# Two buffers instead of one for the residual tile and the output tile at a block's end

### Which function is being tuned?

```python
def _act_quant(x):
    scale = 127.0 / jnp.clip(jnp.max(jnp.abs(x), axis=-1, keepdims=True), 1e-05)
    xq = jnp.clip(jnp.round(x * scale), -128.0, 127.0) / scale
    return x + jax.lax.stop_gradient(xq - x)
def _bitlinear(x, w):
    return jnp.einsum('bsi,oi->bso', _act_quant(x), _weight_quant(w))
...
x = x + attention(_layernorm(x))          # written to x1_scr
h = silu(_bitlinear(n, w_gate)) * _bitlinear(n, w_up)   # n = _layernorm(x); h is written to h_scr
x = x + _bitlinear(h, w_down)             # the last stage
```

### What does the change do?

`x1t` and `ot` each get a second buffer, chosen by the slice's parity, with a scheduler name of its own; the tile of the stage in SBUF grows by 2048 floats a partition.

```diff
-            nc.sbuf_tensor("afG", [128, 22656], F32) as afG,
+            nc.sbuf_tensor("afG", [128, 24704], F32) as afG,
...
-            X1T, OUT = 16384, 17408
-            ROWW, RMH, RROW = 18432, 18560, 20608
+            X1T, OUT = 16384, 18432
+            ROWW, RMH, RROW = 20480, 20608, 22656
...
                 for sl in range(4):
                     tok0 = tb2 * 512 + sl * 128
-                    x1t = afG[:, X1T:X1T + 1024]
+                    sp = sl % 2
+                    x1t = afG[:, X1T + sp * 1024:X1T + (sp + 1) * 1024]
                     S.dma("sync", x1t, x1_scr.ap()[tok0:tok0 + 128, :],
-                          ("x1t", "x1s"), ("x1t",))
+                          (f"x1t{sp}", "x1s"), (f"x1t{sp}",))
...
-                    ot = afG[:, OUT:OUT + 1024]
+                    ot = afG[:, OUT + sp * 1024:OUT + (sp + 1) * 1024]
...
-                             reads=(f"pb{b2}", "x1t"), writes=("ot",))
+                             reads=(f"pb{b2}", f"x1t{sp}"), writes=(f"ot{sp}",))
                     S.dma("scalar", y_h.ap()[tok0:tok0 + 128, :], ot,
-                          ("ot",), ("ys",))
+                          (f"ot{sp}",), ("ys",))
```

### What did one profiled run look like?

How to read it: one execution, slowest core, us unless ns; L and a number is a source line. 1 busy time by engine, 2 the same in 40 slices (tenths; PEclk the granted TensorE clock), 3 DMA queues, 4 the chain that set the end, 5 groups by cost and what they waited for, 6 DMA issues and landing times. The chain is left out here.

```text
span 5487.2 us, 38607 instructions; the slowest of 8 cores (5335.0 to 5487.2 us)
## 1 busy us (share of the span) xinstructions
PE 3664.9 (67%) x9862; PEld 1293.9 (24%) x9862; DVE 1437.6 (26%) x1894; ACT 714.9 (13%) x943; POOL 784.6 (14%) x627
## 2 busy tenths in 40 slices
PE   7796987869868698786964334332786588165555
PEld 2223333233332333323331101100111111011111
DVE  1003021120212202112031121121343245165555
ACT  1000000000000001000002333330010011032222
POOL 0000000000000000000002333331121122054444
PEclk9585675956668576585956667665898799577777
DMA  3001001010010100101014433444211311312222
GB/s 98 17 1 61 0 12 50 8 54 0 12 50 8 54 0 20 42 1 54 0 50 132 138 122 123 136 132 90 56 50 45 79 50 49 75 52 85 76 76 68
DMA packets 226546, 305.60 MB, mean 56 GB/s; under 512 B 128691, under 2 KB 145236, under 8 KB 226340
## 3 DMA queue, kind: packets, MB, share of 16 engines
q1 hardware_dynamic: 72550, 143.44, 8.2%
q10 hardware_dynamic: 142336, 121.66, 8.1%
q0 software_dynamic: 11456, 38.04, 2.0%
HBM read 185.36 MB, written 88.10 MB: 50 GB/s over the span
## 5 line engine op out<-in xcount | busy, mean ns | idle before, releaser
L247 PE MATMUL pb<-afA 128*128 128x256 f32 (+4 forms) x5184 | 1980.3, 491 | 253.5 <-ACT afA L584 13.9
L247 PEld LDWEIGHTS pb<-afA 128*128 128x128 f32 (+4 forms) x5184 | 806.9, 208 | 1425.6 <-issue 1410.4
L247 PE MATMUL pb<-abF 128*128 128x512 bf16 x2048 | 600.7, 385 | 255.7 <-DMA abF<-tg_scr 102.7
L247 PE MATMUL pb<-afB 128*128 128x512 f32 x512 | 326.4, 729 | 475.3 <-DMA afB<-ctx_scr 452.9
L260 DVE COPY afA<-pb 128x512 f32<-128x512 f32 (+1 forms) x128 | 88.0, 687 | 1925.5 <-PE pb L247 1854.9
L252 PE MATMUL pb<-cst,afA 64*80 64x64 f32 (+2 forms) x848 | 292.9, 371 | 325.2 <-DVE afA L260 210.5
L247 PE MATMUL pb<-abG 128*128 128x512 bf16 x1024 | 347.1, 475 | 239.3 <-DVE abG L949 225.8
L86 POOL DMA_DIRECT2D ctx_scr<-afA x16 | 13.2, 826 | 2671.0 <-ACT afA L257 2368.0
L257 ACT COPY afA<-pb 128x512 f32<-128x512 f32 (+1 forms) x128 | 74.5, 582 | 2198.2 <-PE pb L247 1880.8
L247 PEld LDWEIGHTS pb<-abF 128*128 128x128 bf16 x2048 | 126.9, 97 | 730.6 <-issue 701.1
L836 POOL TENSOR_TENSOR afF<-afF 128x512 f32<-128x512 f32 x128 | 161.6, 1263 | 739.2 <-ACT afF L830 739.2
(11 more groups left out here) (112 smaller groups left out, 1791.3 us busy)
## 6 DMA issues: line engine op xcount, KB each, us to landing
h_scr<-afF SPq DMA_DIRECT2D x128, 256.0 KB, 2.3
afG<-h_scr SPq DMA_DIRECT2D x128, 256.0 KB, 3.1
afW<-wg ACTq DMA_DIRECT2D x48, 512.0 KB, 3.6
afW<-wu ACTq DMA_DIRECT2D x48, 512.0 KB, 3.8
afW<-wd ACTq DMA_DIRECT2D x48, 512.0 KB, 3.8
afA<-x SPq DMA_DIRECT2D x16, 512.0 KB, 3.2
ctx_scr<-afA POOLq DMA_DIRECT2D x16, 512.0 KB, 5.4
afW<-wg SPq DMA_DIRECT2D x16, 512.0 KB, 4.4
```

Of the source, the lines that this page charges most:

```text
L247: st=start, sp=stop: t.matmul(o, l, r, start=st, stop=sp),
```

### How fast was the old version?

| what | us |
|---|---|
| median of 2 runs | 5447.99 (5444.91 to 5451.07) |
| the profiled execution's own time | 5488.71 |
| its span on the slowest core, core 3 | 5487.2 |
| spans of the 8 cores | 5335.0 to 5487.2 |
| the last stage's adds (L978), first to last start | 4938.2 to 5482.7 |
| TensorE matmul busy | 3664.9 (67%) |
| VectorE busy | 1437.6 (26%) |
| GpSimd busy | 784.6 (14%) |
| ScalarE busy | 714.9 (13%) |

### What was predicted before the run?

The prediction took single-buffer waits for load and store to bound the block ends, and TensorE's transposes once doubled. Four blocks at 8.5 us each give 34 us: 5448 less 34 is 5414 us, range 5385 to 5442 us.

### Did it help?

The edit saved 0.8% of the run time.

The changed kernel takes 5428.01 us (median of 30 runs) against 5455.71 us for the kernel before (29 runs). The ratio is 0.992, with a 95% interval of 0.9892 to 0.9948, which of 5455.71 is a gain of 28 to 59 us. The two medians, of all runs, are 27.7 us apart, just outside that interval; the ratio is formed from the undisturbed runs alone.

What follows compares the result with a forecast made beforehand.

Steps and rivals of the forecast that it cites:

- The sum of 34 us: Last stage, ends of the four token blocks: 8.5 us less for each block, 34 us in all.
- TensorE as the new bound of a block's end: End of each block, last stage: with two buffers TensorE's pace is left, 32 transposes in 15.7 us.
- the term of each of the four blocks: End of each token block in the last stage: 8.5 us gained, taken alike for all four.
- The next block starts 8.5 to 9 us earlier: Between blocks: GpSimd begins near 4951, but ScalarE must first issue the last store, after 4952.5; 8.5 us taken.
- At most some tenths come back: A block's adds: load 2, released at about 4941, lands about when its transposes are done, costing at most some tenths.
- The rival of the prediction by which transfers stretch each other from 5 to 8 us: Block ends, weaker rival: loads and stores overlapping more stretch each other, leaving some 15 us of gain; no own chance given.
- Denser transposes and the granted clock: Strongest rival, slowest core: 0.01 of clock lost, about 61 us, giving 5475 us; slower by over 2% had chance 0.01.

### Why was the prediction right, and which term was mis-sized?

The main cause of the gain is that most waits of the residual adds for DMA are gone. With one residual tile and one output tile, the adds of slices 1 to 3 (a slice is 128 tokens, a block has four) in each of four blocks waited 5.3 us for the load and the store that the slice before had released, 63.3 us in all on one core. With two of each, 11.9 us are left by the same view, and the part of the kernel from the first block's end to the last add (the stretch) went from 554.4 to 530.7 us (median of 8 cores). The prediction was 5414 us, 34 us or 0.6% less, from this cause; the measured time is 5428.01 us against 5455.71, with a ratio of 0.992 (0.9892 to 0.9948). Direction and cause held. The sum of 34 us was about 10 too large for the touched part. That the whole kernel's time still came out near the forecast is in part luck: the ratio of 0.992 stands for some 44 us, the two medians for 27.7, and the touched part explains 23.7 of either.

**TensorE as the new bound of a block's end: held.** The prediction took TensorE's pace of 16 transposes in 7.85 us and said 15.7 us for 32; they took 15.78 us in one piece. In block 4 the adds took 13.80 us from first to last instead of 22.29, 8.5 us less, where 8.5 was forecast (the term of each of the four blocks).

**"The next block starts 8.5 to 9 us earlier", in blocks 1 to 3: mis-sized.** The forecast took 8.5 us for each. It measured 4.4, 5.4 and 7.1 us on one core. The prediction reckoned with ScalarE having to issue the last store first, but let that issue follow the last add at once. It does not: all stores carry one name in the scheduler, each waits for the one before to land, and three stores in a row took 4.96, 7.33 and 3.44 us, so ScalarE was free for the next block 2.5 us after the last add. The name was in the code before, and its wait lay inside the wait for the single output tile: giving each store its own name in the kernel before did not shorten the stretch (556.9 us against 554.4), in the changed kernel it took it from 530.7 to 519.7 us. That is 34.7 us below the kernel before, the sum that was forecast, and on one core the four blocks gave 8.6, 9.1, 8.4 and 8.5 us. The forecast of the stretch was right for a kernel without the shared name.

**"At most some tenths come back" in a block's adds: too small.** The forecast had looked only at the third residual load there, not at the wait for the store whose output tile slice 3 writes again. In blocks 1 to 3 of the changed kernel the adds took 15.2 to 16.9 us, where block 4 has 13.80. The loads of the next block's h tiles now run beside the second store, which took 7.33 us in block 1 where stores beside a residual load take about 5. With these loads held back until the adds were done, that store took 4.3 us and the adds of blocks 1 to 3 took 14.35 us, but the next block then began later and the stretch was 532.6 us. The rival of the prediction by which transfers stretch each other from 5 to 8 us and leave some 15 us of the gain thus came true in part: its mechanism is there, but with a name for each store it cost almost nothing. How this looks in the trace, as the DMA share in tenths and the GB/s of 40 slices between 4800 and 4825 us of the changed kernel:

```profile
DMA  0000000004699975699767899998679720099000
GB/s 0 0 0 0 0 0 0 0 0 52 111 354 419 419 315 72 151 374 220 92 75 131 285 439 416 397 406 308 193 233 416 321 92 0 7 387 419 26 0 0
```

The fullest slices show 416 to 439 GB/s, with load and store both moving. Where the h loads were held back, one store with nothing beside it landed in 2.7 us and moved 393 GB/s in its two full slices of 0.5 us. One transfer comes near to filling the engines, and two share them. The Trainium skill, DMA: Bandwidth & Descriptors, section Specifications, states a fabric ceiling of 435 GB/s; the trace agrees to within 1%, with 439 GB/s in its fullest slice. The same page of the Trainium skill, under "Issuing engines are not separate DMA queues", has the transfers of all issuing engines run on the same 16 DMA engines and interleave; the trace agrees, with stores from ScalarE's queue stretched by loads from SyncE's.

**Denser transposes and the granted clock: did not occur.** The strongest rival was that TensorE's clock would fall by 0.01 and cost 61 us. The transposes ran at a granted clock of 0.50 (the lower level, 1.2 GHz) before and after. In the three stretches of about 146 us between the blocks' ends the clock was 0.76, 0.78 and 0.78 before, and 0.80, 0.75 and 0.78 after. The time from ScalarE's start in a block to that block's first add was 150.7, 150.0 and 149.6 us before, and 150.3, 150.1 and 149.9 after, all on core 3. The rows of the profile for the end of block 1 (window, its length, busy us and count of each of the five engines, then clock, DMA share, GB/s), of the kernel before and then of the changed one, both on core 3:

```profile
4936.00:4962.00 26.00, 13.54 (x32) 5.40 (x32) 5.53 (x8) 0.03 (x1) 1.26 (x1) 0.50 0.48 156
```

```profile
4800.00:4822.00 22.00, 13.15 (x32) 5.20 (x32) 5.53 (x8) 0.38 (x1) 1.26 (x1) 0.50 0.56 181
```

**What stays open.** The interval of the whole kernel's gain begins at 28 us, above the 23.7 us of the touched part. The new layout alone gave no gain that can be seen (ratio 1.001, 0.9968 to 1.0051), though this does not rule out the few us that are missing. The kernel with own names for the stores has a ratio of 0.9942 (0.9906 to 0.9978), no better than the changed kernel's, though its touched part is 11.0 us shorter; by the medians of all runs it gained more (5407.88 against 5454.72 us, 46.8 us). So the whole time scatters by about as much as the difference: the cores reached the last stage's first block end between 4777.7 and 4929.7 us in one execution of the same code. That this scatter, which goes with the mean clock, makes up the rest is likely and not shown.

### What carries over to other kernels?

Two buffers pay in full only when every resource that makes the step wait has two: with the residual tile alone doubled this kernel's stretch lost 10.2 us, with the output tile alone 1.6, with both 23.7. When doubling a buffer, read the scheduler's names of the destination as well: a name that all stores share costs nothing while the single buffer holds them (556.9 against 554.4 us) and becomes the next limit once it does not (11.0 us). Ask too what is queued behind the transfer that now starts earlier, since it will run beside the one that is being waited for.

### What did the runs show of the hardware?

A 512 KB store from SBUF to HBM took 2.7 us with nothing beside it (in the kernel with the h loads held back), about 4.9 us beside a residual load of the same size, and up to 7.33 us in the changed kernel with several h loads of 256 KB in flight on the other queue. I had taken 5 us as the store's own time from the kernel before, where each store had a load beside it.

The time of the whole kernel scatters more than a change of this size: cores that run the same code reached the same point up to 152 us apart (4777.7 to 4929.7 us), while the stretch behind it agreed within 4.1 us over the 8 cores of the kernel before (553.1 to 557.2).
